# After attention in a four-layer graph network: norms, tables and batch sums in groups of seven tiles, the output in seven pieces

## The chip, the cores and the metric

One Trainium2 chip, one NeuronCore. The metric is the device time of one execution in microseconds (us); lower is better. The engines: TensorE (PE, with its weight loads as PEld), VectorE (DVE), ScalarE (ACT), GpSimd (POOL), and SyncE (SP), which here only issues DMAs.

## The reference, cut to what matters

6250 nodes with 64 features, 206250 edges. Four graph layers, each added to its input and followed by a layer norm over the 64 features. The change lies behind the third layer (attention) and in the fourth:

```
x = _layernorm(x + L2(x))            # L2: attention; returns out + bias + x
# L3:
h = gcn_conv(x, src, dst, W1, b1)    # D^-1/2 (A + I) D^-1/2 (x W1) + b1
h = leaky_relu(batchnorm(h, gamma1, beta1), 0.01)
h = gcn_conv(h, src, dst, W2, b2)
h = leaky_relu(batchnorm(h, gamma2, beta2), 0.01)
x = _layernorm(x + h)
# batchnorm: mean and variance of each of the 64 features over all 6250 nodes
```

## The kernel before, in words

The nodes lie in `NB` = 49 tiles of 128 rows: X, T and Z (alias `LT`, scratch) are 128 partitions x 49 tiles x 64 features, so an elementwise instruction over all nodes has 3136 elements a partition. Stages, in order: the edges are sorted into cells and one-hot matrices and the first layer is summed (to about 2180 us); two graph convolutions of the second layer (passes 0 and 1); attention (to about 3470 us); two graph convolutions of the fourth layer (passes 2 and 3), each followed by its batch norm; the last layer norm; the output.

A **pass** multiplies by the 0/1 adjacency matrix. PE runs it in `RANGES` = 7 ranges of `GROUP` = 7 tiles. `collect(k)` (L1412 to L1425) takes for range k all 49 source tiles in order: each source tile t of the table T2 is the stationary operand of two matmuls (512 and 384 columns) over the adjacency rows AR of that range; 98 matmuls and 7 closing ones. ACT copies the result out of PSUM (L1450); `weigh(k)` multiplies it by the weights (14 records of L1434), and DVE takes it (`finish2`, L1610): two instructions of 448 elements a range. PE's order is collect(0), collect(1), weigh(0), collect(2), weigh(1), ..., collect(6), weigh(5), weigh(6). Before collect(0) PE waits for `table_ready`. SP loads the AR rows of a range as soon as the slot is free (two slots of 7 tiles); for pass 2 it also waits for `attended`.

The **table** T2 of a pass is 16-bit: for each tile 64 columns with the high part of the scaled input and 64 with what is left. `dve_pass` makes it after `scale_of`, which reads all of T for its largest absolute value, has PE spread it over the partitions (`pe_peak`) and turns it into a scale and its inverse.

Between passes 2 and 3 and after pass 3, DVE works alone on whole arrays: a sum over the tiles for each feature (L1620), PE's sum over the partitions (`pe_total`, a matmul with ones), subtract the mean (L1629), square (L1622), sum again (L1624), PE again, root (DVE asks ACT through `root_in`, `root_out`), scale, shift, leaky relu (L1632 to L1634); then the next table, or X + T (L1635) and `layer_norm` (L1387 to L1397: sum, mean, subtract, square, sum, root, scale, each over all 49 tiles). Behind attention stand, in the same way, two whole-array instructions on X (L1974, L1975), five small ones that check the inputs (L1978 to L1982), `layer_norm`, X times `dis` into T (L1608), `scale_of` and the table.

`do` makes DVE wait for the end of each instruction, so its chain is strictly serial; `tell` is a semaphore increment by its sequencer. At the end one DMA of 48 tiles (L1494) and one of the last rows (L1495) write the output. The other program, `general`, is a branch that these inputs don't take.

Of the kernel before, what the change touches and what calls it, by code (L numbers as in the profile page):

```python
# [9 lines left out]
ALU = mybir.AluOpType  # L10
# [1023 lines left out]
def gnn_kernel(nc, a, out):  # L1034
# [13 lines left out]
    with ctx:  # L1048
        sems = {}

        def S(name):
            if name not in sems:
                sems[name] = ctx.enter_context(nc.semaphore(name))
            return sems[name]
# [294 lines left out]
        def pe_peak(pe):  # L1349
            pe_total(pe, ps[:, 7, 0:P], lin_in[0][:, 0, :])  # L1350
# [128 lines left out]
        def sync_after_edges(sp):  # L1479
            for b in range(2):  # L1480
                sp.wait_ge(S(f"stored{b}"), 80 * len(range(b, NB, 2)))
            sp.wait_ge(S("z_taken"), NB)
            sync_pass(sp, 0)
            sync_pass(sp, 1)
            if HALF:
                sp.wait_ge(S("half"), 1)
                sp.dma_start(out[0:FULLB * P, :].rearrange("(b p) f -> p b f", p=P), X[:, 0:FULLB, :]).then_inc(S("out"), 16)
                sp.wait_ge(S("out"), 16)
                return
            sync_attention(sp)  # L1490
# [15 lines left out]
        def pe_after_edges(pe):  # L1506
            pe_linear(pe, "update")
            pe_linear(pe, "gcn11")
            pe_peak(pe)
            pe_pass(pe, 0)  # L1510
            pe_total(pe, ps[:, 6, 0:2], oks[:, 6:8])
            pe_peak(pe)
            pe_pass(pe, 1)
            if HALF:
                return
            pe_linear(pe, "attend")
            pe_attention(pe)
            pe_total(pe, ps[:, 6, 0:1], oks[:, 6:7])
            for n in range(2):
                pe_peak(pe)  # L1520
                pe_pass(pe, 2 + n)
                for m in range(2):
                    pe_total(pe, ps[:, 7, 0:D], nt[:, 0, :])
            pe.sem_inc(S("main_done"), 1)
            general_branch(pe, general_pe)

        def act_after_edges(act):
# [12 lines left out]
            root(act, NB)  # L1540
            for n in range(2):
                act_pass(act, 2 + n, 0)
                root(act, D)
            root(act, NB)
            act.sem_inc(S("main_done"), 1)
            general_branch(act, general_act)

        def dve_after_edges(dve):
# [51 lines left out]
            layer_norm(dve, 0, NB)  # L1600
# [5 lines left out]
            for n in range(2):  # L1606
                b_, gamma, beta = bias[:, 5 + 3 * n, :], bias[:, 6 + 3 * n, :], bias[:, 7 + 3 * n, :]
                do(TT(T[:, :, :], X[:, :, :] if n == 0 else T[:, :, :], over(dis[:, :], D), ALU.mult))  # L1608

                def finish2(v, b0, nb):  # L1610
                    t = T[:, b0:b0 + nb, :]
                    TT(t, v, over(disb[:, b0:b0 + nb], D), ALU.mult).then_inc(S("weighed_taken"), 1)
                    dve.wait_ge(S("weighed_taken"), (2 + n) * RANGES + b0 // GROUP + 1)
                    do(TT(t, t, row(b_, nb), ALU.add))
                dve_pass(dve, 2 + n, T[:, :, :], finish2)
                do(TS(T[:, NB - 1, :], T[:, NB - 1, :], real[:, 0:1], None, ALU.mult))
                s0, s1 = nt[:, 0, :], nt[:, 1, :]
                for m in range(2):
                    if m == 0:
                        do(dve.tensor_reduce(s0, T[:, :, :].rearrange("p b f -> p f b"), AX, ALU.add))  # L1620
                    else:
                        do(TT(LT[:, :, :], T[:, :, :], T[:, :, :], ALU.mult))  # L1622
                        do(TS(LT[:, NB - 1, :], LT[:, NB - 1, :], real[:, 0:1], None, ALU.mult))
                        do(dve.tensor_reduce(s0, LT[:, :, :].rearrange("p b f -> p f b"), AX, ALU.add))  # L1624
                    tell("total_in")
                    total(dve)
                    do(TS(s1, ps[:, 7, 0:D], 1.0 / N, EPS * m, ALU.mult, ALU.add))
                    if m == 0:
                        do(TT(T[:, :, :], T[:, :, :], row(s1, NB), ALU.subtract))  # L1629
                rsqrt(dve, s1, D)  # L1630
                do(TT(s1, s1, gamma, ALU.mult))
                do(TT(T[:, :, :], T[:, :, :], row(s1, NB), ALU.mult))  # L1632
                do(TT(T[:, :, :], T[:, :, :], row(beta, NB), ALU.add))
                do(STT(T[:, :, :], T[:, :, :], 0.01, T[:, :, :], ALU.mult, ALU.max))  # L1634
# [220 lines left out]
        def dve_attention(dve):  # L1855
# [118 lines left out]
            do(STT(X[:, :, :], X[:, :, :], 2.0, ZD[:, :, 0:D], ALU.mult, ALU.add))  # L1974
            do(TT(X[:, :, :], X[:, :, :], row(bias[:, 4, :], NB), ALU.add))  # L1975
# [560 lines left out]
```

## Time and profile before

| | us |
|---|---|
| runs | 3925.36, 3929.93, 3936.12; median 3929.93 |
| the profiled execution: its time | 3931.86 |
| its span | 3930.0 |
| busy DVE / PE / ACT / POOL | 2751.6 / 2838.2 / 1836.3 / 1846.6 |
| mean granted TensorE clock | 0.842 |

The time of the execution is its span and 1.9 us around it. The last 460 us of the span (from 3470) belong to the stages that the change touches. In the timeline rows below the first number is the start in us from the beginning of the span, the second what the group took; in the windows rows it is the busy time of each engine in that stretch.

### The profile page before, as it was taken

To read this page: it belongs to the slowest core of one execution; us is meant where nothing else is said; L and a number is where in the kernel's file an instruction comes from. 1 tells how busy PE (TensorE), PEld (TensorE's weight loads), DVE (VectorE), ACT (ScalarE), POOL (GpSimd) and SP (SyncE) were. 2 spreads that over 40 slices of the span, in tenths; PEclk is the share of its full clock that TensorE was granted. 3 is DMA by queue.
4 is the path that set the end of the run, shared out by engine and by line. 5 is a ranking of instruction groups with operands and counts; after the bars stand their busy time and mean duration, and the time that the engine had idled before them with its cause. 6 is when DMAs were issued, how large, how long until landed. Compare 5 with 4: busy or idle time off the path is not lost.

```text
span 3930.0 us, 96535 instructions
## 1 busy us (share of the span) xinstructions
PE 2838.2 (72%) x39611; PEld 2306.0 (59%) x39611; DVE 2751.6 (70%) x4994; ACT 1836.3 (47%) x3573; POOL 1846.6 (47%) x2034
## 2 busy tenths in 40 slices
PE   3666666666666766666666598968999899839593
PEld 3555555555555555555554454558888888825251
DVE  4788887888887888887886601358888888870505
ACT  1466676766766767766666200024444444400000
POOL 4677777777777777777775000013333333300000
PEclk6799999999998999998997699977777777769796
DMA  7466656666656566666644355624444443427270
GB/s 178 161 219 237 231 197 231 219 235 230 223 195 243 208 237 232 218 205 245 210 164 147 152 221 221 261 91 162 148 151 162 162 151 148 153 117 291 119 290 20
DMA packets 224976, 754.83 MB, mean 192 GB/s; under 512 B 68653, under 2 KB 82797, under 8 KB 218264
## 3 DMA queue, kind: packets, MB, share of 16 engines
q1 hardware_dynamic: 171736, 690.67, 48.0%
q0 software_dynamic: 52800, 57.90, 5.0%
q8 instruction: 325, 5.32, 0.6%
q14 instruction: 115, 0.94, 0.1%
HBM read 433.12 MB, written 315.25 MB: 190 GB/s over the span
## 4 chain that ended last, share of the span: by engine, by line
PE 37%; DVE 21%; POOL 13%; DMA 10%; issue 9%; ACT 7%; SPq 2%; DVEq 0%; POOLq 0%; ACTq 0%
PE ps L1421 13%; POOL cells L2143 13%; DMA RB<-cells 5%; PE ps L1756 4%; DMA cells<-empty 3%; PE ps L1706 3%; PE ps L1747 2%; ACT TA L2311 2%; DVE r_hot L2428 2%; DVE hot L2429 2%; ACT MB L1799 2%; PE ps L2202 2%; DVE MB L1921 2%; PE ps L2206 2%; PE ps L2181 2%
## 5 line engine op out<-in xcount | busy, mean ns | idle before, releaser
L2143 POOL DMA_INDIRECT cells<-rows,idx x1628 | 1574.5, 967 | 552.9 <-issue 487.9
L2311 ACT ACTIVATE TA<-ps 128x512 fp8e4<-128x512 f32 x1225 | 676.1, 601 | 513.2 <-PE ps L2206 502.1
L2206 PE MATMUL ps<-hot,r_hot 128*128 128x256 fp8e4 x2450 | 421.3, 289 | 476.9 <-DVE hot L2429 456.0
L2206 PEld LDWEIGHTS ps<-hot,r_hot 128*128 128x128 fp8e4 x2450 | 201.4, 101 | 609.9 <-DVE hot L2429 534.3
L1421 PE MATMUL ps<-AR,T 128*128 128x512 fp8e4 (+1 forms) x2744 | 532.2, 356 | 34.8 <-DVEq L1279 34.8
L1838 POOL TENSOR_TENSOR step<-ext 50x129 f32<-50x129 f32 x49 | 54.2, 1105 | 1025.1 <-ACT ext L1807 1025.1
L2428 DVE TENSOR_TENSOR r_hot<-ps,RB 128x512 fp8e4<-128x512 f32 (+1 forms) x637 | 422.2, 663 | 151.8 <-DMA RB<-cells 147.8
L1421 PEld LDWEIGHTS ps<-AR,T 128*128 128x128 f16 x2744 | 270.6, 99 | 287.5 <-DVEq L1279 35.8
L2429 DVE TENSOR_TENSOR hot<-ps,RB 128x512 fp8e4<-128x512 f32 (+1 forms) x637 | 419.3, 658 | 0.0
L2308 ACT CAST TD<-ps 128x512 fp8e4<-128x512 f32 (+1 forms) x637 | 363.2, 570 | 56.6 <-PE ps L2202 20.0
L2202 PE MATMUL ps<-hot 128*128 128x128 fp8e4 x2450 | 252.3, 226 | 181.4 <-ACT TA L2311 176.3
L2440 DVE SCALAR_TENSOR_TENSOR Y<-ps,Y 128x512 f16<-128x512 f32 (+1 forms) x343 | 216.6, 632 | 196.9 <-ACT Y L2326 194.6
L1450 ACT COPY OT<-ps 128x896 f32<-128x896 f32 x28 | 25.3, 905 | 599.1 <-PE ps L1424 599.1
L1788 ACT COPY HK<-ps 128x476 f32<-128x476 f32 (+1 forms) x392 | 182.3, 521 | 261.9 <-PE ps L1706 255.5
L2181 PE MATMUL ps<-WE,xT 128*128 128x136 f32 (+1 forms) x1628 | 283.6, 313 | 12.3 <-ACT rows L2289 8.7
L2202 PEld LDWEIGHTS ps<-hot 128*128 128x128 fp8e4 x2450 | 153.9, 99 | 229.4 <-issue 215.9
L2224 PE MATMUL ps<-G,TA 128*128 128x64 f16 x4900 | 259.5, 197 | 9.7 <-DVE Y L2440 8.9
L2235 PE MATMUL ps<-Y,hot 128*128 128x129 f16 x2450 | 263.0, 231 | 1.2 <-DVE Y L2440 1.2
L2224 PEld LDWEIGHTS ps<-G,TA 128*128 128x128 fp8e4 x4900 | 238.5, 101 | 38.4 <-issue 14.9
L2181 PEld LDWEIGHTS ps<-WE,xT 128*128 128x128 f32 (+1 forms) x1628 | 236.8, 211 | 17.7 <-issue 12.0
L1756 PEld LDWEIGHTS ps<-MB,dh 128*128 128x128 fp8e4 x2450 | 224.6, 127 | 22.0 <-DVE MB L1921 18.6
L1756 PE MATMUL ps<-MB,dh 128*128 128x136 f16 x2450 | 229.2, 277 | 10.7 <-DVE MB L1921 6.1
(268 smaller groups left out, 4993.5 us busy)
## 6 DMA issues: line engine op xcount, KB each, us to landing
AR<-adj SPq DMA_DIRECT2D x196, 800.0 KB, 9.9
cells<-empty SPq DMA_DIRECT2D x49, 1750.0 KB
RB<-cells SPq DMA_DIRECT2D x49, 1750.0 KB, 7.8
xe<-edge_attr SPq DMA_DIRECT2D x73, 704.0 KB
d_hots<-hot SPq DMA_DIRECT2D x49, 800.0 KB
r_turned<-TA SPq DMA_DIRECT2D x49, 800.0 KB
adj<-TA SPq DMA_DIRECT2D x49, 800.0 KB
d_turned<-TD SPq DMA_DIRECT2D x49, 800.0 KB
```

Source lines behind the costliest of these rows:

```text
L1421: pe.matmul(ps[:, b0 + h, 0:(m1 - m0) * P].rearrange("p (m n) -> p m n", n=P), T2[:, t, :], AR[:, s0 + m0:s0 + m1, t * P:(t + 1) * P], sta ...
L1756: last = pe.matmul(ps[:, 6, 0:2 * KW_], dh[n % 3][:, t * P:(t + 1) * P], MB[n % 2][:, t, :, :].rearrange("p a f -> p (a f)"), start=t == 0 ...
L2143: g.indirect_dma_start(out=cells, out_offset=bass.IndirectOffsetOnAxis(ap=idx[c % 4][0:m, u:u + 1], axis=0), in_=rows[c % 4][0:m, u, :], i ...
L2181: last = pe.matmul(ps[0:n, 1, v * 136:(v + 1) * 136], xT[:, k, 0:n], WE[:, :], start=True, stop=True)
L2202: last = pe.matmul(ps_fill[f % 2][:, k * P:(k + 1) * P], d_hot[i % 2][:, t0 + k, :], ident8, start=True, stop=True)
L2206: last = pe.matmul(ps_fill[f % 2][:, at:at + 2 * P].rearrange("p (k n) -> p k n", k=2), r_hot[g % 3][:, k, :], ident_and(i % 2, t), start= ...
L2224: last = pe.matmul(ps_gat[m % 2][:, t - 2 * UNIT * (u // 2), :], TA[:, i % 2, 0, t * P:(t + 1) * P], G[:, q, half, :], start=half == 0, st ...
L2235: last = pe.matmul(ps_z, d_hot[i % 2][:, t, :], Y[m % 3][:, t - 2 * UNIT * (u // 2), :], start=t == 0, stop=t == TILES - 1, skip_group_che ...
L2308: act.copy(TD[:, i % 2, t0 * P:(t0 + n) * P], ps_fill[f % 2][:, 0:n * P], saturate=False).then_inc(S("fill_kept"), 1)
L2311: act.activation(TA[:, i % 2, :, t1 * P:(t1 + m) * P].rearrange("p k (t n) -> p t k n", n=P), ps_fill[f % 2][:, 0:2 * P * m].rearrange("p ...
L2428: TT(r_hot[g % 3][:, 0:n, :], at, RB[i % 2][:, t0:t0 + n, D + HEADS].unsqueeze(2).to_broadcast([P, n, P]), ALU.is_equal, saturate=False)
L2429: TT(d_hot[i % 2][:, t0:t0 + n, :], at, RB[i % 2][:, t0:t0 + n, D + HEADS + 1].unsqueeze(2).to_broadcast([P, n, P]), ALU.is_equal, saturat ...
```

## The change

It changes only what follows the end of attention. Passes 0 and 1 and all before stay as they are. Five parts:

1. **Layer norms by groups.** `norm_statistics` goes through seven groups of seven tiles: what prepares X (`prepare`: L1974 and L1975 by groups, or batch norm's last steps and X + T), sum, mean, subtract; ACT squares the group (`act_squares`), and DVE sums the squares one group behind. Root and reciprocal are for all 49 tiles at once.
2. **Tables by groups.** Scaling, high part (now an ACT copy) and low part of a group of seven tiles, then `t2_ready`; collect(0) of passes 2 and 3 waits at every seventh tile for its group instead of for `table_ready`.
3. **Scales by bounds.** Pass 2 uses the constant PEAK/8 (a normed row has no element over 8): `scale_of` and its PE step fall away. Pass 3 bounds the largest value from the largest |T| of each feature, slope and offset: small instructions and one PE step.
4. **Batch sums within the passes.** While PE works on the next ranges, DVE sums T and T*T over each range's seven tiles (and for pass 2 takes the largest |T|). The values are shifted by a mean estimated from range 0 alone, for which PE does one extra sum over the partitions after collect(2), before weigh(1). One sum over the partitions of 128 columns ends each pass, in place of two of 64.
5. **Output in seven pieces**, each as soon as its group is scaled, and the last rows.

```
@@ pe_pass
                 for t in range(NB):
+                    if n0 >= 2 and k == 0 and t % GROUP == 0:
+                        pe.wait_ge(S("t2_ready"), (n0 - 2) * RANGES + t // GROUP + 1)
...
-            pe.wait_ge(S("table_ready"), n0 + (2 if n0 < 2 else 3))
+            if n0 < 2:
+                pe.wait_ge(S("table_ready"), n0 + 2)
             for k in range(RANGES):
                 collect(k)
+                if n0 >= 2 and k == 2:
+                    pe_total(pe, ps[:, 7, 0:D], nt[:, 0, :])
@@ sync_after_edges
-            sp.wait_ge(S("result"), 1)
-            sp.dma_start(out[0:FULLB * P, :].rearrange("(b p) f -> p b f", p=P), X[:, 0:FULLB, :]).then_inc(S("out"), 16)
+            for k in range(RANGES):
+                b0, b1 = k * GROUP, min((k + 1) * GROUP, FULLB)
+                sp.wait_ge(S("result"), k + 1)
+                sp.dma_start(out[b0 * P:b1 * P, :].rearrange("(b p) f -> p b f", p=P), X[:, b0:b1, :]).then_inc(S("out"), 16)
@@ act_after_edges
+        def act_squares(act, n):
+            for k in range(RANGES):
+                act.wait_ge(S("centred"), n * RANGES + k + 1)
+                act.activation(LT[:, b0:b0 + GROUP, :], X[:, b0:b0 + GROUP, :], ACT.Square).then_inc(S("squares"), 1)
...
             act_attention(act)
+            act_squares(act, 0)
             root(act, NB)
             for n in range(2):
+                for k in range(RANGES):
+                    act.wait_ge(S("t_ready"), n * RANGES + k + 1)
+                    act.copy(T2[:, b0:b0 + GROUP, 0:D], T[:, b0:b0 + GROUP, :]).then_inc(S("hi_ready"), 1)
                 act_pass(act, 2 + n, 0)
                 root(act, D)
+            act_squares(act, 1)
@@ dve_after_edges (the last two loops make the tables of passes 2 and 3)
+            def norm_statistics(n, prepare):
+                for k in range(RANGES):
+                    prepare(b0)
+                    do(dve.tensor_reduce(m[:, b0:b0 + GROUP], x, AX, ALU.add))
+                    do(TS(m[:, b0:b0 + GROUP], m[:, b0:b0 + GROUP], 1.0 / D, None, ALU.mult))
+                    do(TT(x, x, over(m[:, b0:b0 + GROUP], D), ALU.subtract))
+                    tell("centred")
+                    if k > 0:
+                        take_squares(k - 1)
+            def add_statistics(n, k):
+                do(dve.tensor_reduce(to[:, 0:D], t.rearrange("p b f -> p f b"), AX, ALU.add))
+                do(TT(square, t, t, ALU.mult))
+                do(dve.tensor_reduce(to[:, D:2 * D], square.rearrange("p b f -> p f b"), AX, ALU.add))
+                if k > 0:
+                    do(TT(acc, acc, part, ALU.add))
+                if n == 0:
+                    do(dve.tensor_reduce(most if k == 0 else away, t.rearrange("p b f -> p f b"), AX, ALU.max, apply_absolute_value=True))
+                    if k > 0:
+                        do(TT(most, most, away, ALU.max))
+            for k in range(RANGES):
+                do(TT(X[:, b0:b0 + GROUP, :], X[:, b0:b0 + GROUP, :], over(v[:, b0:b0 + GROUP], D), ALU.mult))
+                weigh_normed(b0)
+                if k > 0:
+                    low_table(0, k - 1)
...
+            for k in range(RANGES):
+                normalise(k, slope, offset)
+                STT(t, t, scale, over(dis[:, b0:b0 + GROUP], D), ALU.mult, ALU.mult).then_inc(S("t_ready"), 1)
+                if k > 0:
+                    low_table(1, k - 1)
```

The start of pass 3 on PE. Before: the step of `scale_of` (L1343), then the pass, which waits once for the whole table:

```order
L1343 MATMUL ps<-lin_in_75,ones 128x128 [waits total_in]
L1421 MATMUL ps<-AR,T_120 128x512 [waits turned_kept,a_rows1,table_ready]
L1421 MATMUL ps<-AR,T_120 128x384
L1421 MATMUL ps<-AR,T_120 128x512
L1421 MATMUL ps<-AR,T_120 128x384
```

Now (from the last step before the pass; the next five rows alternate in the same way up to the second wait):

```order
L1343 MATMUL ps<-lin_in_75,ones 128x128 [waits total_in]
L1423 MATMUL ps<-AR,T_120 128x512 [waits t2_ready,turned_kept,a_rows1]
L1423 MATMUL ps<-AR,T_120 128x384
...
L1423 MATMUL ps<-AR,T_120 128x512 [waits t2_ready]
L1423 MATMUL ps<-AR,T_120 128x384
```

The one wait for the table became seven, one in front of each 14 matmuls.

ACT behind attention (`Z` is the scratch array, `rs_out` the root, `OT` the result of a range, `T_120` the table). Before:

```order
L1799 CAST MB_133<-HK_130 128x25x68 [waits weighted,msg] x2
L1384 ACT_TABLE_LOAD
L1384 ACTIVATE rs_out<-rs_in 128x49 [waits root_in]
L1450 COPY OT_122<-ps 128x896 [waits weighed,a_used]
L1450 COPY OT_123<-ps 128x896 [waits weighed,a_used]
```

Now:

```order
L1927 CAST MB_133<-HK_130 128x25x68 [waits weighted,msg] x2
L1538 ACTIVATE Z<-X 128x448 [waits centred] x7
L1384 ACT_TABLE_LOAD
L1384 ACTIVATE rs_out<-rs_in 128x49 [waits root_in]
L1559 CAST T_120<-T 128x7x64 [waits t_ready] x7
L1455 COPY OT_122<-ps 128x896 [waits weighed,a_used]
```

The load of the root's table stood right behind attention and now stands behind the seventh square.

## Rows read from the trace of the kernel before

**Rows 1.** The page: the chain that ended last, shares of the span.

```profile
PE 37%; DVE 21%; POOL 13%; DMA 10%; issue 9%; ACT 7%; SPq 2%; DVEq 0%; POOLq 0%; ACTq 0%
```

**Rows 2.** The chain of waits, 3340 to 3930: start, us, what.

```profile
3519.31 20.16 PE ps L1421 x98
...
3558.79 1.56 PE ps L1434 x14
3560.35 18.54 PE ps L1421 x98
...
3715.04 21.27 PE ps L1421 x98
3736.31 0.39 PE ps L1424 x7
```

**Rows 3.** The timeline of DVE from the end of attention to pass 2.

```profile
3474.78 3.42 DVE L1974 SCALAR_TENSOR_TENSOR X<-X,ZD 128x3136 f32<-128x3136 f32 x1
3478.24 3.42 DVE L1975 TENSOR_TENSOR X<-X,bias 128x3136 f32<-128x3136 f32 x1
...
3483.08 3.42 DVE L1390 TENSOR_REDUCE nt<-X 128x49 f32<-128x3136 f32 x1 [0.24 <-DVE oks L1982]
...
3499.38 3.42 DVE L1397 TENSOR_TENSOR X<-X,nt 128x3136 f32<-128x3136 f32 x1
```

**Rows 4.** Windows, a stretch while pass 2's first rows load (last columns: clock, DMA, GB/s).

```profile
3490.00:3494.00 4.00, 0.00 (x0) 0.00 (x0) 3.93 (x3) 0.00 (x0) 0.00 (x0) 0.50 1.03 430
```

**Rows 5.** The timeline of DVE in pass 1, where groups of seven tiles are normed.

```profile
2550.98 0.62 DVE L1590 TENSOR_TENSOR X<-X,bias 128x448 f32<-128x448 f32 x1
2551.64 0.62 DVE L1390 TENSOR_REDUCE nt<-X 128x7 f32<-128x448 f32 x1
2552.29 0.17 DVE L1391 TENSOR_SCALAR nt<-nt 128x7 f32<-128x7 f32 x1
```

**Rows 6.** The timeline of DVE from pass 2's last ranges to pass 3.

```profile
3662.93 0.62 DVE L1612 TENSOR_TENSOR T<-ps,disb 128x448 f32<-128x448 f32 x1 [19.21 <-PE ps L1434]
...
3666.10 5.39 DVE L1620 TENSOR_REDUCE nt<-T 128x64 f32<-128x3136 f32 x1
...
3686.27 0.19 DVE L1368 COPY rs_in<-nt 128x64 f32<-128x64 f32 x1
...
3688.44 0.23 DVE L1631 TENSOR_TENSOR nt<-nt,bias 128x64 f32<-128x64 f32 x1
...
3707.22 0.29 DVE L1361 TENSOR_REDUCE nt<-ps 128x1 f32<-128x128 f32 x1 [0.95 <-PE ps L1343]
```

**Rows 7.** The timeline of PE: a sum over the partitions, 64 columns.

```profile
3671.59 0.69 PE L1343 MATMUL ps<-nt,ones 128*128 128x64 f32 x2 [7.21 <-DVEq L1279]
```

**Rows 8.** The timeline of ACT: table loads, at the start and behind attention.

```profile
14.44 1.28 ACT L2278 ACT_TABLE_LOAD   x1 [14.44 <-PE ps L2158]
15.73 0.58 ACT L2278 COPY xT<-ps 128x512 f32<-128x512 f32 x1
...
3460.54 1.28 ACT L1384 ACT_TABLE_LOAD   x1
```

**Rows 9.** The timeline of DVE: pass 3's last range but one, the last instruction.

```profile
3859.76 0.62 DVE L1612 TENSOR_TENSOR T<-ps,disb 128x448 f32<-128x448 f32 x1 [19.21 <-PE ps L1434]
...
3915.65 3.43 DVE L1397 TENSOR_TENSOR X<-X,nt 128x3136 f32<-128x3136 f32 x1
```

**Rows 10.** Windows, the output's transfer: its first full stretch, and the end.

```profile
3920.00:3922.00 2.00, 0.00 (x0) 0.00 (x0) 0.00 (x0) 0.00 (x0) 0.00 (x0) 0.50 0.90 202
...
3928.00:3930.00 2.00, 0.00 (x0) 0.00 (x0) 0.00 (x0) 0.00 (x0) 0.00 (x0) 0.50 0.01 3
```

**Rows 11.** Windows, the third and fourth us of pass 3.

```profile
3717.00:3719.00 2.00, 2.00 (x7) 0.82 (x6) 0.00 (x0) 0.00 (x0) 0.00 (x0) 0.50 0.00 0
```

**Rows 12.** Windows, 20 us within pass 1, and 20 us of attention.

```profile
2525.00:2545.00 20.00, 20.00 (x118) 11.25 (x116) 6.37 (x16) 1.11 (x2) 0.00 (x0) 1.00 0.73 288
```

```profile
3430.00:3450.00 20.00, 12.80 (x289) 11.86 (x289) 16.86 (x30) 6.88 (x8) 4.75 (x8) 0.67 0.01 5
```

More of the change, by code:

```diff
@@ L1599, in dve_after_edges, with add_attended, weigh_normed, low_table @@
             dve_attention(dve)
-            layer_norm(dve, 0, NB)
+            def add_attended(b0):
+                x = X[:, b0:b0 + GROUP, :]
+                do(STT(x, x, 2.0, ZD[:, b0:b0 + GROUP, 0:D], ALU.mult, ALU.add))
+                do(TT(x, x, row(bias[:, 4, :], GROUP), ALU.add))
+            def weigh_normed(b0):
+                STT(T[:, b0:b0 + GROUP, :], X[:, b0:b0 + GROUP, :], PEAK / 8.0, over(dis[:, b0:b0 + GROUP], D), ALU.mult, ALU.mult).then_inc(S("t_ready"), 1)
+            def low_table(n, k):
+                b0 = k * GROUP
+                dve.wait_ge(S("hi_ready"), n * RANGES + k + 1)
+                TT(T2[:, b0:b0 + GROUP, D:2 * D], T[:, b0:b0 + GROUP, :], T2[:, b0:b0 + GROUP, 0:D], ALU.subtract).then_inc(S("t2_ready"), 1)
@@ new lines, in dve_after_edges @@
+            acc, shift, most = lin_in[1][:, 0, :], lin_in[1][:, 1, 0:D], lin_in[1][:, 1, D:2 * D]
+            part, away = lin_in[2][:, 0, :], lin_in[2][:, 1, 0:D]
+            def add_statistics(n, k):
+                b0 = k * GROUP
+                t, square = T[:, b0:b0 + GROUP, :], LT[:, b0:b0 + GROUP, :]
+                to = acc if k == 0 else part
+                if k == RANGES - 1:
+                    do(TS(T[:, NB - 1, :], T[:, NB - 1, :], real[:, 0:1], None, ALU.mult))
+                do(dve.tensor_reduce(to[:, 0:D], t.rearrange("p b f -> p f b"), AX, ALU.add))
[7 more added lines that the diff above has]
+                        do(TT(most, most, away, ALU.max))
@@ new lines, in pass_with_statistics @@
+            def pass_with_statistics(n):
+                b_, gamma, beta = bias[:, 5 + 3 * n, :], bias[:, 6 + 3 * n, :], bias[:, 7 + 3 * n, :]
+                for k in range(RANGES):
+                    q, b0 = (2 + n) * RANGES + k, k * GROUP
+                    t = T[:, b0:b0 + GROUP, :]
+                    if k == 1:
+                        total(dve)
+                        do(TS(away, ps[:, 7, 0:D], -1.0 / (GROUP * P), None, ALU.mult))
+                        do(TT(shift, b_, away, ALU.add))
+                        do(TT(T[:, 0:GROUP, :], T[:, 0:GROUP, :], row(away, GROUP), ALU.add))
+                        add_statistics(n, 0)
+                    dve.wait_ge(S("weighed"), q + 1)
+                    v = ps[:, 4 + q % 2, 0:GROUP * D].rearrange("p (b f) -> p b f", b=GROUP)
+                    TT(t, v, over(disb[:, b0:b0 + GROUP], D), ALU.mult).then_inc(S("weighed_taken"), 1)
+                    dve.wait_ge(S("weighed_taken"), q + 1)
+                    do(TT(t, t, row(b_ if k == 0 else shift, GROUP), ALU.add))
+                    if k == 0:
+                        do(dve.tensor_reduce(nt[:, 0, :], t.rearrange("p b f -> p f b"), AX, ALU.add))
+                        tell("total_in")
+                    else:
+                        add_statistics(n, k)
+                tell("total_in")
+                total(dve)
+                mean, var, w = nt[:, 0, :], nt[:, 1, :], nt[:, 2, :]
+                do(TS(nt[:, 0:2, :], ps[:, 7, 0:2 * D].rearrange("p (a f) -> p a f", a=2), 1.0 / N, None, ALU.mult))
+                do(TT(w, mean, mean, ALU.mult))
+                do(TT(var, var, w, ALU.subtract))
+                do(TS(var, var, 0.0, EPS, ALU.max, ALU.add))
+                rsqrt(dve, var, D)
+                do(TT(var, var, gamma, ALU.mult))
+                do(TT(w, mean, var, ALU.mult))
+                do(TT(mean, beta, w, ALU.subtract))
+                return var, mean
@@ new lines, in normalise @@
+            def normalise(k, slope, offset):
+                t = T[:, k * GROUP:(k + 1) * GROUP, :]
+                do(TT(t, t, row(slope, GROUP), ALU.mult))
+                do(TT(t, t, row(offset, GROUP), ALU.add))
+                do(STT(t, t, 0.01, t, ALU.mult, ALU.max))
+            v = norm_statistics(0, add_attended)
+            do(TS(disb[:, :], dis[:, :], 8.0 / (PEAK * ONE8), None, ALU.mult))
+            for k in range(RANGES):
+                b0 = k * GROUP
+                do(TT(X[:, b0:b0 + GROUP, :], X[:, b0:b0 + GROUP, :], over(v[:, b0:b0 + GROUP], D), ALU.mult))
+                weigh_normed(b0)
+                if k > 0:
+                    low_table(0, k - 1)
@@ L1601, in dve_after_edges @@
+            low_table(0, RANGES - 1)
             total(dve)
@@ L1604, in dve_after_edges @@
             tell("flag_ready")
[L1606 to L1634, printed above, removed]
@@ L1635, in dve_after_edges @@
-            do(TT(X[:, :, :], X[:, :, :], T[:, :, :], ALU.add))
-            layer_norm(dve, 0, NB)
-            tell("result")
+            slope, offset = pass_with_statistics(0)
+            peak, scale, back = nt[:, 3, 0:1], nt[:, 3, 1:2], nt[:, 3, 2:3]
+            do(TT(away, most, slope, ALU.mult))
+            do(dve.tensor_reduce(peak, away, AX, ALU.max, apply_absolute_value=True))
+            do(dve.tensor_reduce(scale, offset, AX, ALU.max, apply_absolute_value=True))
+            do(TT(peak, peak, scale, ALU.add))
@@ new lines, in dve_after_edges @@
+            do(TS(lin_in[0][:, 0, :], ident[:, :], peak, None, ALU.mult))
+            tell("total_in")
+            total(dve)
+            do(dve.tensor_reduce(peak, ps[:, 7, 0:P], AX, ALU.max))
+            do(TS(back, peak, 1.0 / BIG, 1.0 / PEAK, ALU.max, ALU.mult))
+            do(dve.reciprocal(scale, back))
+            for k in range(RANGES):
+                b0 = k * GROUP
+                t = T[:, b0:b0 + GROUP, :]
+                normalise(k, slope, offset)
+                STT(t, t, scale, over(dis[:, b0:b0 + GROUP], D), ALU.mult, ALU.mult).then_inc(S("t_ready"), 1)
+                if k > 0:
+                    low_table(1, k - 1)
@@ new lines, in dve_after_edges, with add_convolved @@
+            low_table(1, RANGES - 1)
+            do(TS(disb[:, :], dis[:, :], back, 1.0 / ONE8, ALU.mult, ALU.mult))
+            slope, offset = pass_with_statistics(1)
+            do(CP(part[:, 0:D], slope))
+            do(CP(part[:, D:2 * D], offset))
+            def add_convolved(b0):
+                normalise(b0 // GROUP, part[:, 0:D], part[:, D:2 * D])
+                do(TT(X[:, b0:b0 + GROUP, :], X[:, b0:b0 + GROUP, :], T[:, b0:b0 + GROUP, :], ALU.add))
+            v = norm_statistics(1, add_convolved)
@@ L1638, in dve_after_edges @@
+            for k in range(RANGES):
+                b0 = k * GROUP
+                TT(X[:, b0:b0 + GROUP, :], X[:, b0:b0 + GROUP, :], over(v[:, b0:b0 + GROUP], D), ALU.mult).then_inc(S("result"), 1)
+            dve.wait_ge(S("result"), RANGES)
             tell("main_done")
@@ L1973, in dve_attention @@
                 do(TT(v[:, :, h, :], v[:, :, h, :], over(den[:, :, h], HD), ALU.mult))
-            do(STT(X[:, :, :], X[:, :, :], 2.0, ZD[:, :, 0:D], ALU.mult, ALU.add))
-            do(TT(X[:, :, :], X[:, :, :], row(bias[:, 4, :], NB), ALU.add))
             whole = wrapped[:, :, 0]
```

21 lines of the change are left out of this document (17 added, 4 removed).

## The prediction

> **What bounds the kernel now.** I read the shares of the chain first: PE 37%, DVE 21% [rows 1]. They are averages over stages, so I went on to the chain in order of time. From 3470 on it is an alternation: either PE works on a pass with DVE nearly idle, or DVE works on whole arrays with PE idle. A steady range of a pass is 18.54 us for its 98 matmuls, 0.39 to close it and 1.56 to weigh [rows 2]: 20.49 us, all PE. Between two passes PE waits for DVE from the last range to the next table. So three stretches of DVE alone are at stake: attention's end to the start of pass 2 (3474.78 to 3519.31), pass 2's end to pass 3 and pass 3's end to the output [rows 2, 3, 6, 9]. What DVE does while PE has 20 us of matmuls costs nothing; what it does alone costs its full length.
>
> **The price of a group.** The change cuts instructions of 3136 elements into seven of 448. Whole ones follow each other every 3.46 us [rows 3]; groups of 448 take 0.62 and follow each other every 0.66 (2550.98, 2551.64), a seven-element one every 0.20 [rows 5]. Seven groups cost 4.62, 1.16 more than the whole. Cutting therefore loses unless PE, ACT or the output starts earlier by it. A `tell` adds about 0.11 (the layer norm's first instruction starts 0.24 after the last, with two tells, against 0.04 otherwise [rows 3]).
>
> **A. Attention's end to pass 2.** Before: 3474.78 to 3519.31, 44.5 us. After, from 3474.78: the five small checks, 1.4 (what lies between L1975's end at 3481.7 and 3483.08) [rows 3], to 3476.2. Seven groups of five instructions of 0.66 (two of `prepare`, sum, subtract, sum of squares), one of 0.20 and a tell: 3.61 each, 25.3. That is longer than the six whole instructions and their small ones were; ACT takes only the square. Then 0.22 and the root, which I take as 2.17 (3686.27 to 3688.44 for 64 columns) [rows 6]: 3503.9. ACT's table load has moved behind the seventh square. It takes 1.28, and the copy behind it starts at once [rows 8]; a square is near the 0.58 of a 512-element copy, and DVE needs the root only after two sums' tail, about 1.8 us after `centred`: 0.65 + 1.28 = 1.93, so 0.15 is exposed. `disb` 0.29, then two groups of X and T (four times 0.66) and the first low part, 0.66: PE starts at 3507.7, **11.6 earlier**. Further groups come every 1.98 us, while PE needs 18.54/7 = 2.65 for each, so it isn't starved. The removed parts are `scale_of`, the whole T and the whole table. SP's row loads start with `attended`, which is told 6.9 earlier; at 430 GB/s [rows 4] range 0's 5.7 MB takes some 14 us and is there by 3491. POOL has nothing here.
>
> **B. Within the passes.** DVE's work a range in pass 2: take and bias 1.32; three sums over tiles, a square, and two small. A sum over tiles reads with a stride and took 5.39 for 3136 elements [rows 6]. No row shows it for 448: in proportion above a fixed 0.15 it is 0.90 (0.94 with its gap); bounds 0.62 (as an unstrided sum [rows 5]) and 1.2. So 5.4 a range, 4.2 in pass 3, and about 5 more once for the shift, under 20.49: hidden. `weigh` needs only the take of two ranges before. PE's extra sum after collect(2) lies on its path, 0.69 [rows 7]; twice: **1.4 later**.
>
> **C. Pass 2's end to the end of pass 3's first range.** Before, from the last range but one (3662.93) to 3736.70: 73.8 [rows 2, 6]. After, counted from there: two ranges with sums, 5.40 and 5.69 (with `real`), 11.1; the sum over the partitions 0.95 [rows 6]; four small to variance 1.1; root 2.17; three of 0.26; the bound, five small 1.3, PE again 0.95, three small 0.7: 19.0. The table's first group: eight instructions and the low part, 5.9, so PE starts at 25.0. Further groups come every 3.30 (five instructions), slower than PE's 2.65; the sixth is ready at 41.4, the seventh 0.7 later. PE finishes at 41.5 + 5.3 + 0.39 = 47.2. The slow first 5 us of a pass (21.27 against 18.54 [rows 2]; clock 0.50 [rows 11]) are caught up while it waits for groups. **26.6 earlier**: the largest term, made of the whole-array work between and of one range of PE that now lies beside DVE.
>
> **D. Pass 3's end to the last scaling.** Before: 3859.76 to 3915.65, 55.9 [rows 9]. After: sums 4.19 + 4.48, partitions 0.95, variance to offset 4.0, two copies 0.4: 14.05; seven groups of seven instructions of 0.66, a small one and a tell, 4.93 each, 34.5; 0.22 and 2.17: 50.9. **5.0 earlier**.
>
> **E. The output.** Before: the scaling starts at 3915.65, the span ends at 3930.0: 14.35. The transfer is full from 3920 (202 GB/s) and over before 3928 [rows 9, 10]; 1.56 MB at about 215 GB/s are 7.3 us. After: first group 0.62, 1.0 to the first bytes, then 7.3 since DVE makes a group in 0.66 and the transfer takes 1.05 for it, and 2.1 to the end: 11.1. **3.3 earlier**. Bounds: 6 earlier (only the last piece left over) and 2.5 later.
>
> Of the transfer's size the Trainium skill says the opposite of what the change does (DMA: Bandwidth & Descriptors, Measured, under Bandwidth): batch to 1 MiB or more; 64 KB take 0.95 us, 1 MB 6.15. Between these a piece of 229 KB would take some 1.84, an estimate by that page; one behind another they would make the output 2.2 later instead, and the sum 5.5 more. No row here shows pieces of this size of 256-byte rows; I stay with the rate of the row, as several pieces are queued at a time.
>
> **The sum.** -11.6 + 1.4 - 26.6 - 5.0 - 3.3 = -45.1. The profiled execution took 3931.86, which gives 3886.8; it stood 1.9 over the median of the runs shown, so I forecast **3885**, 1.1% faster. About 0.3% (12 us) is what a measurement of this kernel can tell from no change.
>
> **Rivals.**
>
> *PE's clock falls while it is starved.* In pass 3's first range PE now works 2.65 of every 3.30 us. If that kept it at the lower level, where pass 3 begins anyway (0.50 [rows 11]), the 98 matmuls would take 37.1 and end at 25.0 + 37.1 + 0.8 = 62.9 instead of 47.2: 3901. Against it: at that level a group takes 5.3, longer than DVE's 3.30, so PE wouldn't be starved and would run without gaps, as in the rows where the clock rose. Chance 0.06. The Trainium skill (TensorE: Matmul & The Clock Gate, "A second HAM failure mode: psum-queue depth-cycling") tells of a kernel whose brief idles between groups of matmuls made the clock swing between its levels; here that gives some time between 3885 and 3901.
>
> *The overlap of table and first range doesn't come about*: PE in effect starts once the last group is there. Pass 2 would start at about 3518.1, 10.4 later than I say, and pass 3's first range would take 21.3 + 0.4 from 42.2, 16.7 more: 3912. For it: nothing in the rows; against it: the order of PE has a wait in front of each 14 matmuls. Chance 0.03.
>
> *Slower than before: DVE's new work within the passes pulls the granted clock down.* In attention DVE is busy 16.9 of 20 us and the clock is 0.67; at 0.67 each of the 14 ranges would take 30.6 instead of 20.49, 141 us in all, and the time is 4026. It passes the old time below a clock of 0.86 (14 x 3.2 us). Against it: in pass 1 DVE is busy 6.37 of 20 us, more than it will be in pass 2, at a clock of 1.00 [rows 12]. Chance 0.02. Sums so slow that PE waits for the take would need over 20.49 a range, four times my figure.
>
> *Cutting costs more than it brings*: each of the some 150 new instructions on DVE's own path is 0.1 dearer (a wait, a tell, a strided write). Then the time is 3900. Counted within the forecast's range.
>
> **How the numbers follow.** The forecast's case has 0.86: 3875 to 3898, from strided sums (ten on the path: -2.8 to +2.6), the output (-2.7 to +5.8), the start-up of the clock (3 either way), the table load (up to 1.3) and the runs' own spread of 5 either way. The first rival adds 0.06 at 3901, others 0.05 farther out, 0.03 unnamed. The range is 3873 to 3900. Faster by over 0.3%: 0.96; within: 0.02; slower: 0.02.
>
> **What would show it.** In the profile after: groups of 448 at 0.66 and strided sums of 448 near 0.90; PE's start of pass 2 some 33 us after L1973's end, with no gap at the waits for groups; in pass 3's first range gaps of about 0.65 before groups four to six, and its end 47 us after the last take but one; steady ranges of 20.49 with clock 1.00 and one of 21.2 in each pass; the output over 11 us after the last scaling starts. Wrong would be: a range longer than 20.5 beside DVE's sums, squares that DVE waits for, a load of ACT's table that holds the root by over a microsecond, output pieces with gaps between them.

## The result, and the profile after

| | before | changed |
|---|---|---|
| median of 4 runs, us | 3927.64 | 3883.84 |
| lowest to highest | 3921.36 to 3936.12 | 3879.30 to 3890.99 |
| span of the profiled execution | 3930.0 | 3877.4 |

The ratio is 0.9889, 95% interval 0.9863 to 0.9915: 1.1% faster, 43.8 us between the medians. The forecast was 3885.

The clean ruler for the change is the **tail**: from the end of attention's last normalisation (four instructions on ZD, ended at 3474.78 before [rows 3]) to the end of the span. It was 455.22 us and is 408.79: **46.4 us** shorter, where the prediction had summed 45.1. The other 6.2 us between the two spans lie ahead of it, in code that is the same in both (last section). The runs of one kernel lie 12 to 15 us apart, so the 43.8 between the medians measure the change less well than the tails do.

The chain's shares after, from the page:

```profile
PE 35%; DVE 20%; POOL 18%; issue 10%; DMA 8%; ACT 7%; SPq 2%; POOLq 0%; DVEq 0%; ACTq 0%
```

They say little, as before [rows 1]. The chain of waits does, in order of time (start, us, what):

```profile
3500.86 21.27 PE ps L1423 x98
...
3541.06 0.39 PE ps L1426 x7
3541.45 1.56 PE ps L1436 x14
3543.02 18.54 PE ps L1423 x98
3563.73 18.54 PE ps L1423 x98
...
3691.93 18.54 PE ps L1423 x98
```

A range is still 18.54, 0.39 and 1.56 [rows 2], with DVE now at work beside it. The one with the extra sum goes from 3543.02 to 3563.73: 20.71 instead of 20.49. The next view is the timeline of all engines behind attention (start, us, engine, line, what, the idle time before it and who ended it):

```profile
3470.00 0.62 DVE L1622 SCALAR_TENSOR_TENSOR X<-X,ZD 128x448 f32<-128x448 f32 x1 [0.24 <-DVE oks L2108]
...
3475.90 0.62 DVE L1640 TENSOR_REDUCE nt<-Z 128x7 f32<-128x448 f32 x1
...
3493.86 0.58 ACT L1538 ACTIVATE Z<-X 128x448 f32<-128x448 f32 x1 [3.03 <-DVEq L1279]
3493.91 1.28 DVE L1640 TENSOR_REDUCE nt<-Z 128x7 f32<-128x448 f32 x2
3494.45 1.28 ACT L1384 ACT_TABLE_LOAD   x1
...
3495.44 0.19 DVE L1368 COPY rs_in<-nt 128x49 f32<-128x49 f32 x1
3495.74 0.24 ACT L1384 ACTIVATE rs_out<-rs_in 128x49 f32<-128x49 f32 x1
...
3498.36 0.62 DVE L1627 SCALAR_TENSOR_TENSOR T<-X,dis 128x448 f32<-128x448 f32 x1
3498.91 0.62 DVE L1721 TENSOR_TENSOR X<-X,nt 128x448 f32<-128x448 f32 x1
...
3500.86 21.27 PE L1423 MATMUL ps<-AR,T 128*128 128x512 fp8e4 x98 [30.41 <-DVE T L1632]
```

The seven groups of the norm fill 3470.00 to 3495.2, 25.2 us, without a wait on ACT's squares. The table load stands behind the seventh square and is over at 3495.73; DVE's request is out at 3495.63, and the root starts 0.11 after that. Before, with no load in the way, the same step took 0.09 (3497.55 to 3497.64), so the load holds the root by some 0.02. The instruction on the next group of X starts 0.55 after the one on T before it, not 0.66: it waits for nothing. PE starts when the first group of the table is there.

Behind pass 2, the timeline of DVE and of PE:

```profile
3645.81 0.62 DVE L1690 TENSOR_TENSOR T<-ps,disb 128x448 f32<-128x448 f32 x1 [15.11 <-PE ps L1436]
...
3647.13 0.91 DVE L1667 TENSOR_REDUCE lin_in<-T 128x64 f32<-128x448 f32 x1
...
3664.71 0.62 DVE L1713 TENSOR_TENSOR T<-T,nt 128x448 f32<-128x448 f32 x1
```

```profile
3670.62 12.09 PE L1423 MATMUL ps<-AR,T 128*128 128x512 fp8e4 x56 [6.67 <-DVE T L1632]
...
3682.96 2.82 PE L1423 MATMUL ps<-AR,T 128*128 128x512 fp8e4 x14 [0.25 <-DVE T L1632]
...
3686.07 5.47 PE L1423 MATMUL ps<-AR,T 128*128 128x512 fp8e4 x28 [0.29 <-DVE T L1632]
```

The strided sum of 448 elements takes 0.91 (taken: 0.90). From the last take but one to the table's start are 18.9 us (taken: 19.0). PE runs four groups in one go, then stands 0.25 and 0.29 before the fifth and the sixth; the sixth and the seventh follow each other without a gap. The windows view has the clock in those gaps and beside DVE's sums, and the output's rate (length; busy PE, PEld, DVE, ACT, POOL; clock; DMA share; GB/s):

```profile
3563.00:3583.00 20.00, 20.00 (x117) 11.05 (x116) 8.87 (x13) 0.30 (x1) 0.00 (x0) 1.00 0.70 285
3583.00:3603.00 20.00, 20.00 (x117) 11.05 (x116) 5.14 (x8) 0.60 (x1) 0.00 (x0) 1.00 0.72 288
...
3682.00:3684.00 2.00, 1.75 (x10) 0.76 (x9) 1.97 (x4) 0.56 (x1) 0.00 (x0) 1.00 0.03 8
3684.00:3686.00 2.00, 1.78 (x10) 0.72 (x8) 1.93 (x4) 0.49 (x1) 0.00 (x0) 1.00 0.00 0
...
3868.00:3870.00 2.00, 0.00 (x0) 0.00 (x0) 1.79 (x4) 0.00 (x0) 0.00 (x0) 0.50 0.98 219
```

The clock is 1.00 in both gaps. At the start of pass 2 it is another matter. The windows that begin 3 to 4 us into its first range, before and then changed:

```profile
3523.00:3525.00 2.00, 2.00 (x13) 1.05 (x11) 0.00 (x0) 0.00 (x0) 0.00 (x0) 1.00 0.00 0
```

```profile
3504.00:3506.00 2.00, 2.00 (x7) 0.76 (x5) 1.97 (x5) 0.80 (x2) 0.00 (x0) 0.50 0.00 0
```

Before, the clock was at its upper level there (the range starts at 3519.31); in the changed kernel it was still at the lower one (from 3500.86), and the range took 21.27 instead of 20.16.

And the last rows of the timeline, where seven scalings follow each other in 3.83 and SP issues a piece for each:

```profile
3865.96 3.83 DVE L1764 TENSOR_TENSOR X<-X,nt 128x448 f32<-128x448 f32 x7
3866.61 5.84 SPq L1501 DMA_DIRECT2D out<-X  x7
```

The pieces run at 219 GB/s. The one transfer before ran at 202 in its first full stretch [rows 10] and at 217 and 221 in the two behind it.

The prediction's terms against the two traces (gain in us):

| term | predicted | measured | from |
|---|---|---|---|
| A, attention to PE's start of pass 2 | 11.6 | 12.3 | 44.53 and 3500.86 - 3468.61 = 32.25 |
| A, pass 2's first range | 0 | -1.1 | 20.16 and 21.27 |
| B, the extra sums of PE | -1.4 | -0.4 | 2 x 0.22 |
| C, last take but one to the end of pass 3's first range | 26.6 | 27.7 | 73.77 and 3691.93 - 3645.81 = 46.12 |
| D, the same take in pass 3 to the last scaling | 5.0 | 5.1 | 55.89 and 3865.96 - 3815.21 = 50.75 |
| E, the last scaling to the end | 3.3 | 2.9 | 14.35 and 11.44 |
| sum | 45.1 | 46.4 | 455.22 - 408.79 |

### The profile page after: what moved, and what is told of

The parts are those of the page before. It is cut to its first block, busy times and chain, and to the rows that moved or that the text cites. A ratio compares the mean times of both kernels' runs of the same rounds, so it can differ in the third digit from the quotient of the medians.

```text
span 3877.4 us, 96782 instructions
## 1 busy us (share of the span) xinstructions
PE 2833.9 (73%) x39609; PEld 2302.6 (59%) x39609; DVE 2767.7 (71%) x5201; ACT 1852.8 (48%) x3601; POOL 1848.6 (48%) x2034
## 4 chain that ended last, share of the span: by engine, by line
PE 35%; DVE 20%; POOL 18%; issue 10%; DMA 8%; ACT 7%; SPq 2%; POOLq 0%; DVEq 0%; ACTq 0%
POOL cells L2269 18%; PE ps L1423 13%; DMA RB<-cells 5%; PE ps L1884 4%; PE ps L1875 2%; PE ps L1834 2%; ACT MB L1927 2%; ACT TA L2437 2%; DVE r_hot L2554 2%; DMA cells<-empty 2%; DVE MB L2049 2%; DVE hot L2555 2%; PE ps L2332 2%; PE ps L2328 2%; PE ps L2307 2%
## 5 line engine op out<-in xcount | busy, mean ns | idle before, releaser
L2307 PE MATMUL ps<-WE,xT 128*128 128x136 f32 (+1 forms) x1628 | 286.3, 315 | 12.3 <-ACT rows L2415 8.7
L2561 DVE SCALAR_TENSOR_TENSOR ps<-RB,scale_s,ps 128x512 f32<-128x512 f32 (+1 forms) x343 | 235.7, 687 | 0.5 <-PE ps L2350 0.5
```

The costliest lines, as they stand in the source:

```text
L2307: last = pe.matmul(ps[0:n, 1, v * 136:(v + 1) * 136], xT[:, k, 0:n], WE[:, :], start=True, stop=True)
```

## The experiments

All but the two versions at the end were run once, and are read by their tails. Tails of the same code repeat (the first experiment's is within 0.1 us of the changed kernel's), but for the clock's start in the first ranges of the two passes: by the chains of waits pass 2's took 20.05 to 21.59 us over the twelve profiles. So what differs by less than 1 us between two tails says little before these ranges are compared.

### Is DVE's work beside the passes free?

```
+                if 0 < k < 5:
+                    do(dve.tensor_reduce(to[:, 0:D], t.rearrange("p b f -> p f b"), AX, ALU.add))
+                    do(TT(square, t, t, ALU.mult))
+                    do(dve.tensor_reduce(to[:, D:2 * D], square.rearrange("p b f -> p f b"), AX, ALU.add))
```

> The changed kernel, but the sums over tiles, the square and the sum of squares of ranges 1 to 4 in both passes are made twice (same results). 2.5 us more of DVE a range, 20 us in all. My theory (all of it lies beside 20.5 us of PE): tail 408.8 as in the changed kernel. Rival (DVE's work takes from PE or delays the take): up to 20 us more; a granted clock under 1.00 in the steady ranges would also speak for it.

Tail 408.87. Twenty us more of DVE's work cost nothing, and in a stretch of 20 us in which DVE was now busy 11.28 (3562.6 to 3582.6) the clock was 1.00. The opposite edit takes the sums out of the passes:

```
-                        add_statistics(n, 0)
...
-                    else:
-                        add_statistics(n, k)
+                for k in range(RANGES):
+                    add_statistics(n, k)
```

> The changed kernel, but the sums of all seven ranges are made after the last range has been taken (the shift by the mean of range 0 stays). My theory: ranges 0 to 4 come onto DVE's own path, 3.5 + 4 x 4.08 = 19.8 in pass 2 and 2.5 + 4 x 2.87 = 14.0 in pass 3: tail 442.6 (408.8 changed). Rival (the gain there comes from the one-step variance and the bound alone, not from working within the pass): tail near 409.

Tail 443.13, 34.3 more, for 33.8 expected. So it is the place of the sums that pays, not their new form alone: without the overlap, 34.3 of the 46.4 us are gone.

### Does PE gain by the table in groups?

```
-                    if n0 >= 2 and k == 0 and t % GROUP == 0:
-                        pe.wait_ge(S("t2_ready"), (n0 - 2) * RANGES + t // GROUP + 1)
+                    if n0 >= 2 and k == 0 and t == 0:
+                        pe.wait_ge(S("t2_ready"), (n0 - 1) * RANGES)
```

> The changed kernel, but collect(0) of passes 2 and 3 waits for all seven groups of the table before its first matmul. My theory: pass 2 starts 9.3 later (after the last low part at 3510.1 instead of 3500.9), pass 3's first range ends at 3686.8 + 21.3 + 0.4 instead of 3691.9, 16.5 later: tail 434.6 (408.8 changed). Rival (PE's overlap with the table brings little, as PE would be slow at its start anyway or is starved): under 415.

Tail 433.84: 25.1 more, for 25.8 expected; pass 2's first range took 20.05 this time and not 21.27, which gave 1.2 back. The rival that the overlap brings little falls.

### Does the clock fall when PE is starved?

The changed kernel has gaps of 0.25 and 0.29 only, fewer and shorter than I had forecast. So I made them longer, by instructions on each group of pass 3's table that write scratch (three; one in the second kernel).

```
+                for _ in range(3):
+                    do(TT(LT[:, b0:b0 + GROUP, :], t, t, ALU.mult))
                 STT(t, t, scale, over(dis[:, b0:b0 + GROUP], D), ALU.mult, ALU.mult).then_inc(S("t_ready"), 1)
```

> The changed kernel with three more DVE instructions (1.98 us) on each group of pass 3's table: a group every 5.1 us, of which PE works 2.65. My theory (the clock stays at the upper level through such gaps and the range ends by DVE): 7 x 1.98 = 13.9 later, tail 422.7. Rival (the clock falls when PE is starved): the last groups and the closing matmuls at half speed, 5.7 more, and some 2 in the next range: tail 428 to 431, granted clock 0.5 to 0.8 between the groups.

Tail 424.36: 15.6 later, between the two theories. The timeline of PE with three more instructions shows why:

```profile
3692.72 2.82 PE L1423 MATMUL ps<-AR,T 128*128 128x512 fp8e4 x14 [1.92 <-DVE T L1632]
3697.80 4.50 PE L1423 MATMUL ps<-AR,T 128*128 128x512 fp8e4 x14 [2.27 <-DVE T L1632]
3702.89 2.82 PE L1423 MATMUL ps<-AR,T 128*128 128x512 fp8e4 x14 [0.58 <-DVE T L1632]
3707.98 7.16 PE L1423 MATMUL ps<-AR,T 128*128 128x512 fp8e4 x28 [2.27 <-DVE T L1632]
```

and its windows over the second and the fourth of these groups:

```profile
3698.00:3700.00 2.00, 2.00 (x8) 0.90 (x7) 1.90 (x4) 0.00 (x0) 0.00 (x0) 0.60 0.00 0
...
3710.00:3712.00 2.00, 2.00 (x7) 0.91 (x6) 0.00 (x0) 0.00 (x0) 0.00 (x0) 0.50 0.00 0
```

Three of the gaps are now 1.92 to 2.27. Behind both gaps of 2.27 the clock fell to its lower level (1.2 of 2.4 GHz), and a group of 14 took 4.50 instead of 2.82; behind the one of 1.92 it stayed up. These are the third to the seventh group of the table. The fourth group's slow run cost nothing, as DVE was still later with the fifth; that of the last two groups took 7.16 instead of 5.47 as in the changed kernel, 1.69: 13.9 + 1.7 is the 15.6 measured. The rival's mechanism exists, at longer gaps than the change has, and costs less than I had priced, because PE catches up while DVE makes the next group. Three long gaps in one execution don't make a limit: what else decides between 1.92 and 2.27 is not shown. The second kernel has one such instruction:

```
+                do(TT(LT[:, b0:b0 + GROUP, :], t, t, ALU.mult))
                 STT(t, t, scale, over(dis[:, b0:b0 + GROUP], D), ALU.mult, ALU.mult).then_inc(S("t_ready"), 1)
```

> The changed kernel with one more DVE instruction (0.66) on each group of pass 3's table: a group every 3.76 us, of which PE works 2.65, gaps near 0.9 (0.3 in the changed kernel, 2.3 with three more, where the clock fell twice and the last two groups took 1.7 longer). If the clock stays up: 7 x 0.66 = 4.6 later, tail 413.4. If it falls as with three more: 415 or more, and a stretch at 0.5 between the groups.

Tail 413.40, the first answer. Its timeline of PE has gaps of 0.74 to 0.95 and every group at full speed:

```profile
3689.98 2.82 PE L1423 MATMUL ps<-AR,T 128*128 128x512 fp8e4 x14 [0.74 <-DVE T L1632]
3693.75 2.82 PE L1423 MATMUL ps<-AR,T 128*128 128x512 fp8e4 x14 [0.95 <-DVE T L1632]
3697.51 5.47 PE L1423 MATMUL ps<-AR,T 128*128 128x512 fp8e4 x28 [0.94 <-DVE T L1632]
```

The two kernels together bound the swing for this code: gaps of 0.25 to 0.95 and the one of 1.92 did nothing, both of 2.27 did. The Trainium skill (TensorE: Matmul & The Clock Gate, "A second HAM failure mode: psum-queue depth-cycling") tells of idles between groups of matmuls that make the clock swing. The trace with three more instructions agrees, with its falls behind both gaps of 2.27.

### What does a sum over the partitions cost in the stream of matmuls?

```
-                    pe_total(pe, ps[:, 7, 0:D], nt[:, 0, :])
+                    for _ in range(5):
+                        pe_total(pe, ps[:, 7, 0:D], nt[:, 0, :])
...
-                        total(dve)
+                        for _ in range(5):
+                            total(dve)
```

> The changed kernel with five of PE's sums over the partitions after collect(2) in each pass instead of one. In the changed kernel one lengthened its range by 0.22, not by the 0.69 that I had taken from one standing alone. Theory now (a sum among other matmuls costs its streaming alone, 0.2): 8 x 0.22 = 1.8 more, tail 410.6. Rival (0.69 each): 5.5 more, tail 414.3.

Tail 410.99, 2.2 more. The chain of waits has the five (ten records) in 1.12, so 0.22 each, where one alone took 0.69 [rows 7]:

```profile
3567.45 1.12 PE ps L1343 x10
```

In pass 3 they take 1.12 too. That makes 1.8 for the eight, as the theory had it. The other 0.4 is not theirs but pass 3's first range: from the last take but one of pass 2 to the first closing matmul of pass 3 are 45.92 us, and 45.56 in the changed kernel. By windows of 1 us the clock came up some 5 us into that range here, and some 3 us into it there.

### Do the output's pieces pay?

```
+            sp.wait_ge(S("result"), RANGES)
+            sp.dma_start(out[0:FULLB * P, :].rearrange("(b p) f -> p b f", p=P), X[:, 0:FULLB, :]).then_inc(S("out"), 16)
```

> The changed kernel with the output in one transfer of 48 tiles after the seventh group, and the last rows. My theory: from the start of the last scaling to the span's end 3.83 + 10.9 = 14.7 instead of 11.4, tail 412.1 (408.8 changed). Rival (pieces of 229 KB run at a lower rate than one of 1.5 MB, an estimate of 2.2 us lost by the pieces): tail 406.6. Rival that pieces make no difference: 408.8.

Tail 412.04, 3.3 more, as expected: the pieces pay because the first is on its way while DVE scales the others. Its timeline has the one transfer issued after the seventh scaling:

```profile
3869.89 3.84 DVE L1762 TENSOR_TENSOR X<-X,nt 128x448 f32<-128x448 f32 x7
3873.75 0.39 SPq L1499 DMA_DIRECT2D out<-X  x1
```

and its windows the rate, 218 GB/s against the pieces' 219:

```profile
3876.00:3878.00 2.00, 0.00 (x0) 0.00 (x0) 0.00 (x0) 0.00 (x0) 0.00 (x0) 0.50 0.96 218
```

The Trainium skill (DMA: Bandwidth & Descriptors, Measured) advises transfers of 1 MiB or more, under a table of loads from HBM; an estimate interpolated from it had the pieces lose 2.2 us. That is not borne out for these stores: pieces of 229 KB in 256-byte rows, several queued, ran as fast as one of 1.5 MB. The measurement decides.

### Do the layer norms gain by being cut?

The prediction held that cutting loses on DVE's own path. So I put both norms' statistics back to whole arrays and kept the rest; `act_squares` goes, DVE squares again.

```
+                prepare(0, NB)
+                do(dve.tensor_reduce(m, x, AX, ALU.add))
+                do(TS(m, m, 1.0 / D, None, ALU.mult))
+                do(TT(x, x, over(m, D), ALU.subtract))
+                do(TT(t, x, x, ALU.mult))
+                do(dve.tensor_reduce(v, t, AX, ALU.add))
...
```

> The changed kernel with both layer norms' statistics over all 49 tiles at once, the square by DVE again; scaling still in seven groups. My theory: behind attention six instructions of 3.46 and 0.2, 21.0 instead of 25.2; behind pass 3 eight and 0.2, 27.9 instead of 34.5: tail 398.0 (408.8 changed). The rival that the cut with ACT's squares is a gain says 7 or more above 408.8, two squares of 3.46 being back on DVE.

Tail 398.37: 10.4 earlier than the changed kernel. Cutting the norms in seven was a loss, even with ACT's squares. One cut lets ACT square the first part while DVE prepares the second, at 0.19 an instruction:

```
+        NORMS = ((0, 25), (25, NB))
...
-            for k in range(RANGES):
+            for k, (b0, b1) in enumerate(NORMS):
...
```

> The changed kernel with both layer norms' statistics in two groups (25 and 24 tiles) instead of seven; squares still by ACT one group behind, the scaling still in seven. The tail is the time from the end of attention's last normalisation (the four instructions over ZD) to the span's end: 455.2 us before, 408.8 changed. My theory (on DVE's own path each further cut of an instruction costs 0.19 us and nothing there gains by it): behind attention 5 x 3.65 + 0.4 = 18.7 instead of 25.2, behind pass 3 7 x 3.65 + 0.6 = 26.1 instead of 34.5: 14.9 earlier, tail 393.9, and the time 0.38% under the changed kernel's, about 3869. Rival (the norms gain because they are cut in seven, as ACT then works beside DVE): the tail stays at 408.8 or grows.

Tail 394.86, 13.9 earlier for 14.9 expected; median of 5 runs 3860.68, ratio to the kernel before 0.9831 (0.9818 to 0.9844). In its timeline, all engines, ACT's squares and the table load are hidden behind DVE:

```profile
3491.03 1.48 ACT L1539 ACTIVATE Z<-X 128x1536 f32<-128x1536 f32 x1 [5.96 <-DVEq L1279]
3491.08 3.61 DVE L1641 TENSOR_REDUCE nt<-Z 128x25 f32<-128x1600 f32 x2
3492.53 1.28 ACT L1384 ACT_TABLE_LOAD   x1
```

Of the 1.0 missing, 0.7 is pass 3's first range. There the clock rose later, and a window that starts 4 us into the range is still at the lower level:

```profile
3674.00:3676.00 2.00, 2.00 (x7) 0.84 (x6) 1.93 (x5) 0.46 (x1) 0.00 (x0) 0.50 0.00 0
3676.00:3678.00 2.00, 2.00 (x12) 1.02 (x11) 1.90 (x5) 0.10 (x1) 0.00 (x0) 1.00 0.00 0
```

In the changed kernel, where the range starts at 3670.62, the clock was up in this one:

```profile
3674.00:3676.00 2.00, 2.00 (x13) 1.02 (x11) 1.90 (x4) 0.00 (x0) 0.00 (x0) 1.00 0.00 0
```

Last, what is left on the path at the end of a pass. On top of the halves, ACT now squares T of each pass's last two ranges while DVE sums it:

```
+                late = k >= RANGES - 2
+                if late:
+                    tell("centred")
                 do(dve.tensor_reduce(to[:, 0:D], t.rearrange("p b f -> p f b"), AX, ALU.add))
-                do(TT(square, t, t, ALU.mult))
+                if late:
+                    dve.wait_ge(S("squares"), 2 + 2 * n + k - (RANGES - 2) + 1)
+                else:
+                    do(TT(square, t, t, ALU.mult))
...
```

> The norms in halves (tail 394.9) and, of each pass's last two ranges, T*T by ACT while DVE sums T, instead of by DVE. My theory (after the last matmul every DVE instruction of these two ranges lies on the path): four squares of 0.66 less, four tells of 0.11 more, 2.2 earlier: tail 392.7, give or take 0.7 for when the clock rises in pass 3. Rival (ACT's answer arrives later than DVE's own square would): tail 394.9 or more.

Tail 391.69, 3.2 under the halves'. Of these, 2.1 are the squares (2.2 expected). The rest is the clock's start: 0.7 in pass 3's first range, as the expectation allowed, and 0.3 in pass 2's. Its timeline, all engines, at the last take but one:

```profile
3642.97 0.58 ACT L1565 ACTIVATE Z<-T 128x448 f32<-128x448 f32 x1 [2.10 <-DVEq L1279]
3643.02 0.92 DVE L1674 TENSOR_REDUCE lin_in<-T 128x64 f32<-128x448 f32 x1
3643.98 0.91 DVE L1679 TENSOR_REDUCE lin_in<-Z 128x64 f32<-128x448 f32 x1
```

DVE doesn't wait for ACT. The median of 5 runs is 3859.71, ratio 0.9825 (0.9804 to 0.9846): faster than the kernel before and, by the tail, than the changed one by 17.1 us. The runs can't tell it from the halves; the tails can.

## Why the prediction was right, and where its steps missed

The time fell in the middle of the range, and the mechanisms were those forecast: whole-array work that moved beside PE's matmuls, and a table that PE starts on while it is made. Terms and steps were off, though, and that the median came within 1.2 us of the forecast is in part luck. The misses cancel: A's way to PE's start, C and B brought 0.7, 1.1 and 1.0 more than I said, pass 2's first range and E 1.1 and 0.4 less. And some 6 us between the two profiled executions come from a stage ahead of the change, which no term has.

- **The price of a group** (0.66 for 448 elements, 0.20 for seven, 0.11 for a tell) held throughout, and so did D. What it missed is that an instruction which waits for nothing starts 0.55 after the one before: groups of both tables came a little faster than taken (pass 3: 3.10, not 3.30). That is most of the miss in C (1.1) and part of A's (0.7), and it is why PE's gaps were 0.25 and 0.29 and two, not 0.65 and three.
- **The strided sum**, which no row of before showed, was 0.91 against 0.90 taken.
- **B was mis-sized**: I took the 0.69 of a sum that stands alone [rows 7]; among other matmuls it cost 0.22, and 0.22 again in the five-sum experiment. So the range with the sum was 20.71 and not 21.2. A latency was taken for a cost in a stream.
- **The table load** was seen to move; 0.15 was taken for it, some 0.02 measured.
- **The start-up of the clock** was left to the range. It took 1.1 back in pass 2's first range and moved both versions of the norms by 0.7.
- **E** was 0.4 too high. **The overlap of table and first range**, doubted with 0.03, is worth 25.1. **The clock beside DVE's sums** was 1.00, as pass 1 had shown [rows 12]; the slower rival had nothing. One premise against it was off: in the stretch with the shift, from 3563 to 3583, DVE was busy 8.87 of 20 us, more than the 6.37 of pass 1, and the clock held all the same.
- **The first rival** was right in its mechanism and wrong for the gaps and the price of this change: no fall behind the gaps of 0.25 to 1.92 seen here, a fall behind both of 2.27, and then 1.7 us and not 16.
- The sentence that cutting loses unless another engine starts earlier by it was worth more than I drew from it: by it the seven-fold cut of the norms is a loss of 10.4 inside a change that gains 46.4.

What stays open: no experiment undid the scales by bounds alone, so their share of A and C is not shown. An estimate from the traces: before, from the first instruction of `scale_of` to the table are 5.40 us in either pass (3506.79 to 3512.19, 3702.53 to 3707.93), and the bound's own steps in pass 3 take 2.9 (3661.80 to 3664.71), so some 5.4 in A and 2.5 in C. Nor are the prices found above shares of the gain: 34.3, 25.1 and 3.3 less 10.4 add up to 52.3 and not to 46.4, as each is what undoing one part costs with the others in place. And what decides when the clock rises in a first range is not known from these runs.

## What to carry to other kernels

Move work to where the other engine has a long stretch of its own, and check it by doubling it: if the end doesn't move, it is free. Cut an array into groups only where somebody waits for the first group; on a serial path each further cut costs its fixed time per instruction, and two pieces were enough to hand a step to another engine. Judge such a change by the stretch of the trace that it touches, measured from a fixed event: 46 us were plain there to a tenth, while the rest of the span moved by 6 by itself.

## What the runs showed of the hardware that I had not expected

Code that is the same in all kernels took two lengths. From the first instruction on XZ (2178.42 before) to pass 0 are 85.97 us before and 79.65 in the changed kernel; of the twelve profiles five have 79.6 to 79.7 and seven 85.6 to 86.0. The windows of both kernels in the first layer's product, before and then changed:

```profile
2192.00:2202.00 10.00, 10.00 (x52) 10.00 (x52) 1.79 (x5) 2.61 (x6) 0.00 (x0) 0.50 1.02 421
```

```profile
2194.00:2204.00 10.00, 7.99 (x76) 7.85 (x74) 5.09 (x12) 3.62 (x8) 0.00 (x0) 1.00 1.02 420
```

and the same 98 matmuls of it, by groups:

```profile
L1313 PE MATMUL ps<-WU,lin_in 128*128 128x64 f32 x98 | 22.4, 405 | 0.0
```

```profile
L1313 PE MATMUL ps<-WU,lin_in 128*128 128x64 f32 x98 | 13.5, 280 | 0.0
```

TensorE was busy without a gap in both as long as the product lasted, with 32-bit matmuls (in the changed kernel it is over at 2202, hence the 7.99); before, its clock stayed at the lower level through this product and the transposes in it, 30 us (2182.3 to 2212.3), in the changed kernel it rose within it. In the second product it was the other way round (mean 291 ns before, 405 after), which gives part of it back; all twelve profiles have one of the two products fast and the other slow. What decides it is not known from these runs; in this code a busy engine was no promise that the clock rises.
